# A coupled recurrence: stage terms ahead of the square, a split stage base, and a later gate argument

### Which function is being tuned?

```python
def cell(h, x):                                  # layer 1, 512 times
    gi = x @ W_ih + b_ih
    gh = h @ W_hh + b_hh
    r = sigmoid(i_r + h_r); z = sigmoid(i_z + h_z)
    n = tanh(i_n + r * h_n)
    h_new = (1.0 - z) * n + z * h

def _derivative(q, p, drive, coupling, bias):    # layer 2, four times a step
    i_couple = tanh(q) @ coupling.T
    dq = q - q ** 3 / 3.0 - p + drive + i_couple + bias
    dp = EPSILON * (q + ALPHA - BETA * p)
# q2 = q + 0.5*DT*dq1, q3 = q + 0.5*DT*dq2, q4 = q + DT*dq3
# q_next = clip(q + DT/6 * (dq1 + 2*dq2 + 2*dq3 + dq4), -20, 20), p likewise
```

### Which lines change?

The first stage's base was formed as (min(square, 400) + constant) * q1, scaled and added to the drive, in three dependent operations. Now VectorE forms `linear0`, the linear part with the drive, then min(square, 400) * q1, then the base from both. ScalarE computes the terms of stages 0 and 1 right behind the tanh and ahead of the square, and no longer waits for the cube there. Waits that this order covers are left out on VectorE. The gate argument of half A moves behind half A's reduce in stage 1, and in stage 2 `cubic` moves behind the two operations that form the new h of half A. TensorE's list of products is the same.

```diff
--- before.py
+++ after.py
@@ -124,6 +124,7 @@
         kept = sb("kept", [P, HALVES, HC])
 
         qnext = sb("qnext", [P, KB])
+        linear0 = sb("linear0", [P, KB])
         q1 = sb("q1", [P, KB])
         q1plain = sb("q1plain", [P, KB])
         tfull = sb("tfull", [P, KB])
@@ -167,7 +168,7 @@
                 :, :, 0:COPIES * between].rearrange("p s (r c) -> p r s c", c=between)
         stage_base = psum[:, bank:2 * bank].rearrange("p (a c) -> p a c", a=HALVES)[:, :, 0:HC]
         scratch_at = bank + 2 * HC
-        cub, square0, lowest = [psum[:, scratch_at + i * KB:scratch_at + (i + 1) * KB] for i in range(3)]
+        cub, lowest = [psum[:, scratch_at + i * KB:scratch_at + (i + 1) * KB] for i in range(2)]
         stage3 = [triple(0, half), triple(bank + half, half)]
         stage_out = [copies_out(0, half, KB), copies_out(2 * bank, half, KB)]
         Z_AT, Z_STRIDE = 4 * bank + 112, 400
@@ -266,7 +267,7 @@
         tanh_ready = [[sem(f"tanh_ready{s}{a}") for a in "ab"] for s in range(4)]
         sq_ready = [sem(f"sq_ready{s}") for s in range(4)]
         qterm_ready = [sem(f"qterm_ready{s}") for s in range(4)]
-        pterm_ready, shift_ready = sem("pterm_ready"), sem("shift_ready")
+        pterm_ready, linear_ready = sem("pterm_ready"), sem("linear_ready")
         cub_ready = sem("cub_ready")
         base_ready = sem("base_ready")
         sums_ready = [sem(f"sums_ready{s}") for s in range(4)]
@@ -587,8 +588,8 @@
                             candidate(0, gru)
                         if s == 2 and a == 0 and gru <= T:
                             scaled_omz(1, gru)
-                    if s == 2:
-                        stage_terms(2)
+                    if s < 3:
+                        stage_terms(s)
                     arg, s_next = (in_halves(qnext[:, :]), 0) if s == 3 else (qt, s + 1)
                     if s < 3 or tail <= T:
                         act.activation(in_halves(sq[:, s_next, :]), arg, ACT.Square,
@@ -598,17 +599,12 @@
                             plain_q(t - 1)
                         if gru <= T:
                             sigmoids(0, gru)
-                        act.wait_ge(cub_ready, stage_count(1, now))
-                        stage_terms(0)
-                        if gru <= T:
                             scaled_omz(0, gru)
                         if 3 <= tail <= T:
                             plain_h(tail)
                     if s == 1:
                         if tail <= T:
                             scaled_drive(tail)
-                        act.wait_ge(cub_ready, stage_count(2, now))
-                        stage_terms(1)
                         if gru <= T:
                             sigmoids(1, gru)
                     if s == 2 and gru <= T:
@@ -806,7 +802,6 @@
             def weigh(x, v):
 
                 dve.wait_ge(cand_ready[x], v)
-                dve.wait_ge(omzs_ready[x], v)
                 dve.tensor_tensor(fresh[:, x, :], omzs[:, x, :], cand[:, x, :], ALU.mult).then_inc(fresh_ready[x], 1)
 
             def new_high(x, v):
@@ -814,7 +809,7 @@
                 dve.wait_ge(fresh_ready[x], v)
                 dve.wait_ge(kept_ready[x], v)
                 if v < T:
-                    if x == 0:
+                    if x == 0 and v <= 2:
                         dve.wait_ge(ka_read, v)
                     dve.tensor_tensor(part_of(x, 0), in_k(fresh[:, x, :]), in_k(kept[:, x, :]),
                                       ALU.add).then_inc(hi_ready[x], 1)
@@ -861,22 +856,22 @@
             for a in range(HALVES):
                 split_tanh(0, a, 1, tanh0_ready, a + 1)
 
-            def shift_square(v):
-
-                dve.wait_ge(sq_ready[0], v - 1)
-                dve.tensor_scalar(square0, sq[:, 0, :], CLAMP * CLAMP, LINEAR[0], ALU.min, ALU.add).then_inc(shift_ready, 1)
+            def linear(v):
+
+                dve.wait_ge(q1_ready, v)
+                dve.wait_ge(drive0_ready, v)
+                dve.scalar_tensor_tensor(linear0[:, :], q1[:, :], -STEP[3] / 3 * LINEAR[0], drive0[:, :],
+                                         ALU.mult, ALU.add).then_inc(linear_ready, 1)
 
             def cubic(s, v):
 
                 if s == 0:
-                    dve.wait_ge(shift_ready, v)
+                    dve.wait_ge(sq_ready[0], v - 1)
                     dve.wait_ge(q1_ready, v)
-                    dve.tensor_tensor(cub, square0, q1[:, :], ALU.mult).then_inc(cub_ready, 1)
+                    dve.scalar_tensor_tensor(cub, sq[:, 0, :], CLAMP * CLAMP, q1[:, :], ALU.min, ALU.mult).then_inc(cub_ready, 1)
                 else:
 
                     dve.wait_ge(sq_ready[s], v)
-                    if s == 3:
-                        dve.wait_ge(qterm_ready[s], v)
                     dve.scalar_tensor_tensor(in_halves(cub), in_halves(sq[:, s, :]), LINEAR[s], qt,
                                              ALU.add, ALU.mult).then_inc(cub_ready, 1)
 
@@ -884,8 +879,8 @@
 
                 dve.wait_ge(cub_ready, stage_count(s, v))
                 if s == 0:
-                    dve.wait_ge(drive0_ready, v)
-                    dve.scalar_tensor_tensor(stage_base, in_halves(cub), -STEP[3] / 3, in_halves(drive0[:, :]),
+                    dve.wait_ge(linear_ready, v)
+                    dve.scalar_tensor_tensor(stage_base, in_halves(cub), -STEP[3] / 3, in_halves(linear0[:, :]),
                                              ALU.mult, ALU.add).then_inc(base_ready, 1)
                 else:
                     dve.wait_ge(sums_ready[s - 1], v)
@@ -897,8 +892,6 @@
                 dve.wait_ge(stage_mm[s][a], v)
                 if a == 0:
                     dve.wait_ge(base_ready, stage_count(s, v))
-                    if s in (1, 2):
-                        dve.wait_ge(qterm_ready[s], v)
                 dve.tensor_reduce(qt[:, a, :] if s < 3 else qnext[:, a * HC:(a + 1) * HC],
                                   stage3[a].rearrange("p s c -> p c s")[:, 0:HC, :],
                                   AX.X, ALU.add).then_inc(stage_sum[s][a], 1)
@@ -913,8 +906,8 @@
             link(dve.tensor_scalar(lowest, lowest, clampq[:, 1:2], None, ALU.mult))
             link(dve.tensor_tensor(sq[:, 0, :], condT[:, :, :].rearrange("p k b -> p (k b)"),
                                    condT[:, :, :].rearrange("p k b -> p (k b)"), ALU.mult))
-            dve.tensor_scalar(square0, sq[:, 0, :], LINEAR[0], None, ALU.add).then_inc(shift_ready, 1)
-            cubic(0, 1)
+            linear(1)
+            dve.tensor_tensor(cub, sq[:, 0, :], q1[:, :], ALU.mult).then_inc(cub_ready, 1)
             base(0, 1)
 
             def step(t):
@@ -932,18 +925,19 @@
                 base(1, now)
                 if gated_step:
                     reset(0, gru)
+
+                sum_stage(1, 0, now)
+                if gated_step:
                     argument(0, gru)
-
-                sum_stage(1, 0, now)
                 sum_stage(1, 1, now)
                 split_tanh(2, 0, now, tanh_ready[1][0], now)
                 if gated_step:
                     weigh(0, gru)
                 split_tanh(2, 1, now, tanh_ready[1][1], now)
-                cubic(2, now)
                 if gated_step:
                     new_high(0, gru)
                     new_h_full(0, gru)
+                cubic(2, now)
                 base(2, now)
                 if gated_step:
                     sum_gates(1, gru)
@@ -975,7 +969,7 @@
                 clip(now)
                 if tail <= T:
                     split_tanh(0, 1, tail, tanh_ready[3][1], now)
-                    shift_square(tail)
+                    linear(tail)
                     cubic(0, tail)
                     base(0, tail)
```

### What does the profiler show before the change?

How to read it: one execution, slowest core, us unless ns; L and a number is a source line. 1 busy time by engine, 2 the same in 40 slices (tenths; PEclk the granted TensorE clock), 3 DMA queues, 4 the chain that set the end, 5 groups by cost and what they waited for, 6 DMA issues and landing times.

```text
span 3531.3 us, 297078 instructions
## 1 busy us (share of the span) xinstructions
PE 3432.0 (97%) x115469; PEld 3162.2 (90%) x115469; DVE 2842.0 (80%) x20699; ACT 2612.1 (74%) x23713; POOL 1536.1 (43%) x6169
## 2 busy tenths in 40 slices
PE   8989999999999999999999999999999999999978
PEld 4479999999999999999999999999999999999954
DVE  2068888888888888888888888888888888888876
ACT  3257777777777777777777777777777777777752
POOL 0034444444444444444444444444444444444421
PEclk9999999999999999999999999999999999999978
DMA  3000000000000000000000000000000000000001
GB/s 131 24 26 1 1 1 1 1 1 1 1 1 1 1 1 1 1 1 1 1 1 1 1 1 1 1 1 1 1 1 1 1 1 1 1 1 1 1 2 48
DMA packets 9441, 24.35 MB, mean 7 GB/s; under 512 B 556, under 2 KB 600, under 8 KB 8792
## 3 DMA queue, kind: packets, MB, share of 16 engines
q1 hardware_dynamic: 8832, 19.92, 1.5%
q10 hardware_dynamic: 88, 0.02, 0.0%
HBM read 15.75 MB, written 4.19 MB: 6 GB/s over the span
## 4 chain that ended last, share of the span: by engine, by line
PE 68%; DVE 20%; ACT 7%; issue 5%; DVEq 0%; DMA 0%; ACTq 0%; POOL 0%; POOLq 0%
PE psum L1193 38%; PE psum L1150 23%; PE psum L1120 5%; DVE tpart L857 4%; ACT tpart L582 4%; DVE psum L902 2%; ACT tfull L584 2%; DVE qnext L902 2%; DVE psum L888 2%; DVE psum L874 2%; PE psum L1296 1%; DVE q L909 1%; DVE psum L867 1%; DVE gates L791 1%; DVE psum L892 1%
## 5 line engine op out<-in xcount | busy, mean ns | idle before, releaser
L1193 PE MATMUL psum<-tpart,cpl 128*128 128x32 f16 (+1 forms) x65536 | 1965.9, 175 | 30.7 <-DVE tpart L857 11.1
L1193 PEld LDWEIGHTS psum<-tpart,cpl 128*128 128x128 f16 x65536 | 1781.3, 96 | 144.5 <-DVE tpart L857 54.9
L1150 PE MATMUL psum<-hpart,whh 128*128 128x32 f16 x49152 | 1554.1, 176 | 17.8 <-DVE hpart L833 11.4
L1150 PEld LDWEIGHTS psum<-hpart,whh 128*128 128x128 f16 x49152 | 1375.0, 96 | 26.9 <-DVE hpart L833 18.8
L857 DVE TENSOR_TENSOR tpart<-tfull,tpart 128x8 f16<-128x8 f32 x4096 | 675.1, 165 | 226.6 <-ACT tfull L584 94.5
L582 ACT ACTIVATE tpart<-psum 128x8 f16<-128x8 f32 x3072 | 518.4, 175 | 157.7 <-DVE psum L902 91.5
L902 DVE TENSOR_REDUCE psum<-psum 128x8 f32<-128x24 f32 x3072 | 548.7, 190 | 73.2 <-issue 4.0
L584 ACT ACTIVATE tfull<-psum 128x8 f32<-128x8 f32 x3072 | 520.2, 176 | 0.0
L582 ACT ACTIVATE tpart<-qnext 128x8 f16<-128x8 f32 x1024 | 213.3, 208 | 319.5 <-DVE qnext L902 319.5
L546 ACT ACTIVATE qterm<-psum 128x16 f32<-128x16 f32 x3072 | 390.2, 179 | 78.7 <-DVE psum L880 5.4
L392 POOL TENSOR_TENSOR pterm<-pterm,uhat 128x48 f32<-128x48 f32 x512 | 146.3, 286 | 527.3 <-ACT pterm L553 527.3
(11 more groups left out here) (153 smaller groups left out, 4324.5 us busy)
## 6 DMA issues: line engine op xcount, KB each, us to landing
xrow<-in_x_dram SPq DMA_DIRECT2D x4, 1024.0 KB, 12.0
out_dram<-space SPq DMA_DIRECT2D x16, 256.0 KB, 2.0
wih<-in_L_cond_W_ih_dram SPq DMA_DIRECT2D x3, 1024.0 KB, 10.8
space<-in_L_cond_W_hh_dram SPq DMA_DIRECT2D x1, 3072.0 KB, 20.0
space<-in_L_cond_coupling_dram SPq DMA_DIRECT2D x1, 1024.0 KB, 19.2
xrow<-in_cond_dram SPq DMA_DIRECT2D x1, 1024.0 KB, 4.4
wih<-in_L_cond_Wk_dram SPq DMA_DIRECT2D x1, 1024.0 KB, 5.2
wih<-in_L_cond_Wo_dram SPq DMA_DIRECT2D x1, 1024.0 KB, 8.3
```

What stands on the lines that cost most here:

```text
L1150: mm = pe.matmul(gate_out[x][:, :, :, c * B:(c + 1) * B], whh[:, w, k, n * P:(n + 1) * P], copies_in(hpart[:, k, :, :]), start=(c == 0 and ...
L1193: mm = pe.matmul(stage_out[a][:, 0:reps, :, col:col + B], cpl[:, w, k, n * P:(n + 1) * P], copies_in(tpart[:, s % 2, k, :, :])[:, 0:reps, ...
```

### How fast was the old version?

| | |
|---|---|
| median of 3 runs | 3536.72 us (3535.81 to 3536.73) |
| profiled execution | 3533.15 us, span 3531.3 us |
| PE busy | 3432.0 us (97%) |
| DVE busy | 2842.0 us (80%) |
| ACT busy | 2612.1 us (74%) |
| POOL busy | 1536.1 us (43%) |
| chain that ended last | PE 68%, DVE 20%, ACT 7%, issue 5% |

### Faster or slower?

New time over old: 0.9977, so close to no change.

The changed kernel takes 3526.57 us (median of 11 runs, 3525.5 to 3529.05), the kernel before in the same comparisons 3535.32 us. The ratio is 0.9977, 95% interval 0.9969 to 0.9985: 8.75 us less, where 31 us was forecast.

The account below looks back on a forecast made before the run. It took each stage's half A loop, together with TensorE itself, as the bound. Gains 0.11 + 0.09 - 0.16 + 0.02 = 0.06 us a step, times 512, is 31 us: 3506 us, range 3470 to 3540.

Parts of the forecast that it names:

- The direction: Whole kernel: the change makes it faster, chance 0.76, with 0.12 for within 0.2% and 0.12 for slower.
- Stage 0, the split base: Stage 0: linear and cubic no longer depend on each other, so the base and half A's reduce come 0.11 us earlier.
- Stage 1: the step that failed: Stage 1: 0.09 us gained by moving the argument; the square's delay of about 0.2 us is mostly absorbed.
- the later argument: Stage 1: moving the gate argument (0.23 us) behind half A's reduce gives 0.09 us.
- the products ahead of the square: Stage 1: they delay the square by about 0.2 us, but ScalarE mostly waited for the gate sum there.
- the base keeps slack: Stage 1: despite the square's delay of about 0.2 us, the base still has time to spare.
- Stage 2: right in kind: Stage 2: base follows cubic by 0.2 us, what follows comes about 0.12 us later, and 0.16 us is given back.
- The dropped waits: VectorE's queue: the waits left out gain 0.02 us a step.
- The way to slower that was named: Stage 2: later square and dependent pair push h's low part past TensorE's gate products, losing 0.1 us more; 3557 us.

### Why was the prediction wrong in its size?

The direction held and the time, 3526.57 us, lies within 3470 to 3540, but the forecast was 31 us less and 8.75 us was measured.

**The main cause.** The change carries a large gain and gives nearly all of it back on the order of ScalarE's and VectorE's lists. With the stage terms put back behind the square, and stage 2's cubic put back ahead of the new h, the rest of the change took 3447.63 us (ratio to the kernel before 0.9768, 0.9752 to 0.9785); with them as changed it took 3526.57 (0.9977). So these two orders cost 74 (by the ratios, 0.0209 of 3535) to 79 us (by the medians). The gain is the split base, 59 us alone, and waits that VectorE no longer makes, some 35 us. With the terms behind the square, the late cubic alone costs 58 us (3505.42 against 3447.63), and the early terms cost another 21 us on top of it. The two don't add up in any order: with the terms early, putting the cubic back ahead made the kernel slower (3563.47 us), since it blocks the two operations behind it until the square is there.

**Stage 0, the split base: right.** The forecast took 0.11 us off a reduce that waited for three dependent operations. The median stage 0 fell from 1.591 to 1.488 us in the changed kernel and to 1.474 with the split base alone, which took 3472.14 us, 59 us less than before.

**Stage 1: the step that failed.** The forecast was that the later argument gives 0.09 us, and that the products ahead of the square delay it by 0.2 us, which ScalarE's wait for the gate sum would mostly absorb, "and the base keeps slack". That wait stands behind the square in ScalarE's list, so it can't absorb a delay of the square. Before, the base ended 0.469 us into the stage, and a reduce follows it by 0.105 us at the nearest, so it had some 0.21 us to half A's reduce at 0.785, and 0.12 us to the 0.69 that was forecast (an estimate from the medians). The delay was larger than both. The stage itself starts 0.103 us earlier, and the square doesn't move ahead with it: it is of both halves, and half B's reduce comes 1.00 us behind TensorE's first product in both kernels, its tanh at 1.225 and 1.226. Half B is bound by the products and won nothing. Behind the three products the square started 0.19 us later than before (1.546 against 1.355 us into stage 0) and ended 0.22 us later, which is 0.32 us later against the start of stage 1. The cubic went from 0.082 to 0.338 us, the base from 0.287 to 0.558, and half A's reduce, which follows the base's start by 0.29 us there, from 0.785 to 0.847. Stage 1 grew by 0.061 us where the forecast had it shrink by 0.09. With stage 0's terms alone put ahead of the square, stage 1 went from 1.518 to 1.570 us.

The argument's 0.09 us wasn't there either. With the base early, half A's reduce waits for the terms to be read: VectorE sat idle 0.22 us for them in the step read. There, putting the argument back ahead of the reduce left stage 1 at 1.516 us, and the kernel at 0.9736 of before against 0.9768.

**Stage 2: right in kind.** The forecast was that cubic and base would be a dependent pair 0.2 us apart, and that all behind them would slip about 0.12 us, and it took 0.16 us for it. They stand 0.207 us apart, the gate sum came at 0.547 instead of 0.477, and the stage grew by 0.075 us. The order alone costs more: between two kernels that both have the waits dropped and the terms behind the square, it made the stage 0.134 us longer (1.478 to 1.612). The dropped waits, which took 0.061 us off this stage elsewhere, would make up the difference (an estimate, if the two add up). The way goes by the gates, and not by half A's reduce. Before:

```profile
2003.25 0.96 PE L1193 MATMUL psum<-tpart,cpl 128*128 128x32 f16 x32
...
2003.73 0.22 DVE L791 TENSOR_REDUCE gates<-psum 128x24 f32<-128x72 f32 x1
...
2003.97 0.21 ACT L504 ACTIVATE rz<-gates 128x16 f32<-128x16 f32 x1 [0.17 <-DVE gates L791]
...
2004.22 0.17 DVE L797 TENSOR_TENSOR gated<-gates,rz 128x8 f32<-128x8 f32 x1
...
2004.43 0.23 DVE L802 SCALAR_TENSOR_TENSOR narg<-gated,kap,space 128x8 f32<-128x8 f32 x1
...
2004.57 0.40 DVE L857 TENSOR_TENSOR tpart<-tfull,tpart 128x8 f16<-128x8 f32 x2
```

In the changed kernel, a stage 2 that starts at 1999.82:

```profile
2000.37 0.22 DVE L787 TENSOR_REDUCE gates<-psum 128x24 f32<-128x72 f32 x1
...
2000.62 0.21 ACT L505 ACTIVATE rz<-gates 128x16 f32<-128x16 f32 x1 [0.51 <-DVE gates L787]
...
2000.87 0.17 DVE L793 TENSOR_TENSOR gated<-gates,rz 128x8 f32<-128x8 f32 x1
...
2000.90 0.17 ACT L585 ACTIVATE tfull<-psum 128x8 f32<-128x8 f32 x1
...
2001.07 0.23 DVE L798 SCALAR_TENSOR_TENSOR narg<-gated,kap,space 128x8 f32<-128x8 f32 x1
...
2001.22 0.40 DVE L852 TENSOR_TENSOR tpart<-tfull,tpart 128x8 f16<-128x8 f32 x2
```

Half A's tanh is done at 2001.07, and its split starts only at 2001.22, behind half B's argument on VectorE (0.15 us in the median, in both kernels). The argument waits for the sigmoid, and the sigmoid for the gate sum. So stage 2 ends 1.06 us behind the start of its gate sum in each kernel measured, and each delay of the gate sum is a delay of the stage.

**The dropped waits: mis-sized.** The forecast gave them 0.02 us a step. With four waits a step less beside the split base, the kernel went from 0.9834 to 0.9736 of before: 35 us, 0.07 us a step. In stage 2 the base came at 0.330 instead of 0.394 us and the gate sum at 0.414 instead of 0.478, and the stage fell from 1.537 to 1.476 us. What they are worth behind the late cubic no run shows.

**The sum.** The forecast was -0.11 (stage 0) - 0.09 (stage 1) + 0.16 (stage 2) - 0.02 (waits) = -0.06 us a step. Median lengths of stages 0 to 3 give -0.103 + 0.061 + 0.075 - 0.003 = +0.03, their means -0.113 + 0.045 + 0.074 - 0.013 = -0.007, some 3 us in 512 steps, and the measured 8.75 us are 0.017 a step. So the small net gain is a rest of terms of 0.1 us each, and the experiments, not this sum, carry the result. The error of stage 1 alone, 0.15 us a step by the medians, is more than the whole gain that was forecast; that the time still fell in the range is luck: stage 2 and the waits came out better than forecast.

The way to slower that was named, a later square and the dependent pair pushing the low part of h past TensorE's gate products, was there in part: in stage 2 the low part starts at 0.686 us instead of 0.617, and TensorE's first gate weight load at 0.895 instead of 0.820. It cost nothing more: the last of these loads still starts 0.14 us ahead of the next stage in both kernels.

**TensorE at 98% was no bound.** That share rose from 97% to 98% and the chain's PE share from 68% to 85%, and yet the same TensorE program ran 79 us faster with two orders changed on the other engines, there too with 98% and a chain of 87% PE. Its stage can't start before half A's split, and its busy time is counted over pipelined matmuls whose ends are modelled.

### What carries over to other kernels?

When two halves alternate in a loop, an operation that is sped up on half A's path does not carry half B along: read each half's start from its own releaser before giving an operation slack. An operation put ahead of another on an engine in order costs at the consumer of the other, here the square's cubic and base; removing a wait of 0.22 us by moving three products ahead of the square was paid by a base that came 0.27 us later. For each stage, find what ends last: here stages 0 and 1 follow half A's reduce, and stage 2 follows the gate sum, so the same 0.1 us counts in different places. And when a change holds several orders, measure the parts alone: one part here was worth 59 us, the whole 9.

### What did the runs show that I had not expected?

**Waits that are met long before are not free.** The kernel with the split base alone has four more waits a step on VectorE than the one with the terms behind the square, the cubic ahead and the argument ahead: two for the scaled gate (one for each half), one for a read of h's part by TensorE, one for the terms ahead of stage 3's cubic. In the trace they are three more semaphore instructions a step (9267 against 7731), of 0.021 us each, and one that takes 0.050 instead of 0.021 us. The signals of the first three had come at least 0.34 us ahead. The fourth is met just before the square that the same cubic needs, and this cubic starts at 0.174 us with it and at 0.178 without. Leaving the four out bought 35 us, nearly all in stage 2, and part of it came by way of a second effect, below.

**VectorE beside GpSimd.** In stage 2 VectorE forms the new h (`hs`) from two SBUF tiles while GpSimd adds two others (`uhat`). With the split base alone, GpSimd starts 0.045 us ahead (median):

```profile
2001.48 0.22 POOL L355 TENSOR_TENSOR uhat<-uscaled,bhat 128x16 f32<-128x16 f32 x1 [0.54 <-ACT uscaled L564]
2001.52 0.20 DVE L827 TENSOR_TENSOR hs<-fresh,kept 128x8 f32<-128x8 f32 x1
...
2001.64 0.17 DVE L895 SCALAR_TENSOR_TENSOR psum<-psum,sums 128x16 f32<-128x16 f32 x1
```

With the waits dropped the two come within 0.02 us of each other, and GpSimd's addition takes the longer time:

```profile
2004.91 0.27 POOL L355 TENSOR_TENSOR uhat<-uscaled,bhat 128x16 f32<-128x16 f32 x1 [0.55 <-ACT uscaled L564]
2004.93 0.16 DVE L826 TENSOR_TENSOR hs<-fresh,kept 128x8 f32<-128x8 f32 x1
2005.00 0.17 DVE L892 SCALAR_TENSOR_TENSOR psum<-psum,sums 128x16 f32<-128x16 f32 x1
```

The median `hs` of stage 2 takes 0.195 us there and 0.160 here, and the base follows it by 0.118 and 0.077 us. So 0.04 of the 0.064 us by which the base came earlier goes with this. The Trainium skill, page "SBUF — State Buffer", where it gives the practical consequences of the shared ports, says that a VectorE instruction with two SBUF inputs contends with a GpSimd instruction that reads SBUF, and that the order of issue decides who blocks. The traces agree that one of the two is slowed: VectorE's by 0.035 us here, GpSimd's from 0.221 to 0.266 us, and neither by the other's whole length. They don't show the order of issue. GpSimd's start is recorded first by 0.020 us both in the kernel with only stage 2's cubic put ahead (3563.47 us) and with the terms put behind the square too (3447.63 us), and yet `hs` is the slowed one in the first (0.218 us) and GpSimd's addition in the second (0.266). That one slows the other is read from these durations; no run takes GpSimd's addition away.

**The base and the reduce that reads it.** Half A's reduce starts 0.104 us behind the base's end in stage 0 before (0.764 to 0.868), and 0.107 us in stage 1 of the changed kernel (0.740 to 0.847). Where nothing is late it starts 0.697 us behind the stage's start, in stage 3 of all these kernels and in stage 2 of five. So, as an estimate from these, a base that ends within 0.59 us of the stage's start doesn't hold up the reduce. Beyond it, in the stages whose length follows half A's reduce, the delay is lost: the base of stage 0 ended 0.111 us earlier in the changed kernel, and the stage was 0.103 us shorter.
